# A graph network's first two stages: the order of loads in the first, of `total`, `add` and `low` in the second

## The chip, the cores and the metric

The kernel runs on one core of a Trainium2 chip. Its time is the device time of one execution, in microseconds. The core has a matrix engine (TensorE, PE), three engines for everything else (VectorE, DVE; ScalarE, ACT; GpSimd, POOL), and SyncE (SP), whose program here issues nearly all DMAs. Each engine runs its own program in order and waits on semaphores.

## The reference, cut to what matters

Four layers follow one another on x (8 x 2048 x 128), each behind a layer norm with relu, with a residual. The first, which the change touches, is a graph convolution with a normalised Laplacian; the later ones (attention, a recurrent layer, a perceptron with batch norms) are only moved in time.

```python
h = jnp.maximum(_layernorm(x, axis=-1), 0.0)
HW = jnp.einsum('bnf,fo->bno', h, W)
A_norm = jax.nn.relu((A + A.T) * 0.5)
D = jnp.sum(A_norm, axis=1)
d_inv_sqrt = jnp.where(D > 0, D_safe ** (-0.5), 0.0)
DAD = d_inv_sqrt[:, None] * A_norm * d_inv_sqrt[None, :]
out = jnp.einsum('nm,bmo->bno', jnp.eye(N) - DAD, HW)
x = x + jax.nn.relu(out)
```

## The kernel before, in words

**First stage** (`degrees`). It makes the degrees D and the layer norm's numbers of all of x. The symmetric matrix is read as 16 strips of its upper triangle, strip t being 16-t tiles of 128 x 128 wide, once from A (`up`) and once from its transpose (`lo`). x comes as 16 tiles of 512 KB. SP issues all loads in the sequence of the list `order` (lines 196 to 198): three tiles of x, and then behind each strip two more tiles while there are any, so that x is through with strip 6. VectorE works through the same list: of a strip it takes the diagonal tile (line 280) and adds the two halves (line 283), of a tile of x it takes statistics (line 287, eight instructions), and behind every fourth tile it aggregates four (line 293, 32 instructions) and gives them to GpSimd, which raises them to the power -0.5 (line 255). ScalarE applies relu to a strip and sums its rows (line 264), TensorE sums its columns (line 332, two passes for each 128 x 128 tile). When the list is done VectorE reduces the diagonal tiles (line 299, `dia`, wanted only far later), waits for ScalarE and TensorE, and works out `total`, `flag` and `safe` (lines 303 to 308); GpSimd raises `safe` to the power (line 258, `dinv`), and VectorE makes `gscale` and `gshift` of it (lines 317 and 318). The x tiles have a ring of eight buffers, so a load waits until the tile eight before it has been read. All engines meet between the stages.

**Second stage** (`laplacian`). The product is made in four chunks of 512 columns, each of 16 pieces (the matrix 128 rows deep); a piece is one of 64, numbered gp. Everything is split into a high and a low part, so TensorE does three products for each of 8 blocks of columns, 24 matmuls a piece (line 672). For a piece ScalarE first sums the rows of both loaded halves (`total`, line 460), VectorE then writes a mask and adds the halves (`add`, lines 563 and 564; on a piece that holds part of the diagonal also lines 569 and 571), ScalarE makes `a_hi` (`high`, line 470), and VectorE makes `a_lo` (`low`, lines 580 and 582). In the first chunk there are features as well, one strip of x a piece: ScalarE makes `g_hi` (line 476), VectorE a line (590) and then `g_lo` (596). `raw`, `a_hi`, `a_lo` and `mask` have three buffers. SP's program for each gp is: the two loads of piece gp, once `low`, the mask and `total` of piece gp-3 are done (line 407); the x tile (line 423); the store of mask gp-1, once it is made (line 411). ScalarE's is: features(gp), high(gp), total(gp+2). VectorE's is: features(gp), add(gp+1), low(gp). At gp = 17, 33 and 49 both then copy the last chunk's sums out (`finish`, lines 483 and 602) for TensorE's projection (line 686), which ScalarE reads (line 490) and behind which the next chunk starts. Layer norms of finished rows are worked in between.

Of the kernel before, what the change touches and what calls it, by code (L numbers as in the profile page):

```python
# [8 lines left out]
ALU = mybir.AluOpType  # L9
ACT = mybir.ActivationFunctionType  # L10
AX = mybir.AxisListType
# [3 lines left out]
T = N // P  # L15
# [73 lines left out]
class Program:  # L89
# [3 lines left out]
    def sem(self, name):  # L93
        self.live.append(self.nc.alloc_semaphore(name))
        return self.live[-1]
# [95 lines left out]
def degrees(prog, io, keep, up_d, lo_d, x_tiles, a_col, wc_t):  # L191
# [3 lines left out]

    order = [("x", 0), ("x", 1), ("x", 2)]
    for t in range(T):
        order += [("a", t)] + [("x", k) for k in (2 * t + 3, 2 * t + 4) if k < T]
    with ExitStack() as ctx:
        up = prog.sb(ctx, "d_up", [P, UPPER[T]])  # L200
        lo = prog.sb(ctx, "d_lo", [P, UPPER[T]])
# [7 lines left out]
        diag = prog.sb(ctx, "d_diag", [P, T, P])  # L209
# [11 lines left out]
        measured, powered, own = sem("measured"), sem("powered"), sem("own")  # L221
# [21 lines left out]
        @block.gpsimd  # L243
        def _(pool):
            pool.memset(ident[:, :], 0.0).then_inc(set_up, 1)
            pool.memset(ones[:, :], 1.0).then_inc(set_up, 1)
            pool.wait_ge(set_up, 2)
            pool.affine_select(out=ident[:, :], in_=ident[:, :], compare_op=ALU.not_equal, fill=1.0,
                               base=0, pattern=[[-1, P]], channel_multiplier=1).then_inc(set_up, 1)
            pool.memset(keep["halves"][:, :], -0.5).then_inc(set_up, 1)  # L250
            pool.memset(half[:, :], -0.5).then_inc(set_up, 1)
            pool.wait_ge(set_up, 5)
            for g in range(GROUPS):
                pool.wait_ge(measured, g + 1)
                pool.tensor_tensor(scale[:, g * GW:(g + 1) * GW], var[:, g * GW:(g + 1) * GW],
                                   half[:, g * GW:(g + 1) * GW], ALU.pow).then_inc(powered, 1)
            pool.wait_ge(own, 4)
            pool.tensor_tensor(keep["dinv"][:, :], small[:, 1], keep["halves"][:, :], ALU.pow).then_inc(powered, 1)

        @block.scalar  # L260
# [6 lines left out]
        @block.vector  # L267
        def _(dve):
            dve.wait_ge(set_up, 3)
            dve.wait_ge(wa_in, 32)  # L270
            for k in range(2):
                dve.tensor_scalar(wide_a[:, k], ones[:, 0:1].to_broadcast([P, P]), acol[:, k:k + 1],
                                  None, ALU.mult).then_inc(wa_wide, 1)
            dve.wait_ge(wa_summed, 3)
            dve.tensor_copy(keep["wa"][:, :, :], pw[:, 0:2 * D].rearrange("p (k f) -> p k f", f=D))
            dve.tensor_copy(keep["wacol"][:, :], pw[:, 2 * D:2 * D + 2])
            for kind, t in order:
                if kind == "a":
                    dve.wait_ge(a_in[t], 32)
                    dve.tensor_tensor(diag[:, t], up[:, UPPER[t]:UPPER[t] + P], ident[:, :],  # L280
                                      ALU.mult).then_inc(dia_own, 1)
                    dve.wait_ge(dia_own, t + 1)
                    dve.tensor_tensor(up[:, cut(t)], up[:, cut(t)], lo[:, cut(t)], ALU.add).then_inc(added, 1)
                    continue
                dve.wait_ge(x_in[t % XR], 16 * (t // XR + 1))
                for b in range(B):
                    last = dve.bn_stats(six[:, t * B + b], xt[:, t % XR, b])
                last.then_inc(stats_own, 1)
                if t % GT == GT - 1:
                    g = t // GT  # L290
                    dve.wait_ge(stats_own, t + 1)
                    for k in range(g * GW, (g + 1) * GW):
                        last = dve.bn_aggr(mv[:, k], six[:, k])
                    last.then_inc(stats_done, 1)
                    dve.wait_ge(stats_done, g + 1)
                    at = slice(g * GW, (g + 1) * GW)
                    dve.tensor_scalar(mean[:, at], mv[:, at, 0], -1.0, None, ALU.mult)
                    dve.tensor_scalar(var[:, at], mv[:, at, 1], EPS, None, ALU.add).then_inc(measured, 1)
            dve.tensor_reduce(keep["dia"][:, :], diag[:, :, :], AX.X, ALU.add).then_inc(own, 1)
            dve.wait_ge(relued, T)  # L300
            dve.wait_ge(columned, 1)
            total, safe, flag = small[:, 0], small[:, 1], small[:, 2]
            dve.tensor_scalar(total[:, 0:1], sym[:, 0:1], 1.0, None, ALU.mult)
            dve.tensor_tensor(total[:, 1:T], sym[:, 1:T], pc[:, 1:T], ALU.add).then_inc(own, 1)
            dve.wait_ge(own, 2)
            dve.tensor_scalar(flag, total, 0.0, None, ALU.is_equal).then_inc(own, 1)
            dve.wait_ge(own, 3)
            dve.scalar_tensor_tensor(safe, total, 0.5, flag, ALU.mult, ALU.add).then_inc(own, 1)
            dve.wait_ge(own, 4)
            dve.tensor_scalar(keep["ndeg2"][:, :], safe, -2.0, None, ALU.mult)  # L310
            dve.wait_ge(powered, GROUPS)
            dve.tensor_tensor(mean[:, :], mean[:, :], scale[:, :], ALU.mult).then_inc(own, 1)
            dve.wait_ge(powered, GROUPS + 1)
            dve.wait_ge(own, 5)
            wide = over(keep["dinv"][:, :], B)
            split = lambda a: a.rearrange("p (t b) -> p t b", b=B)
            dve.tensor_tensor(keep["gscale"][:, :, :], split(scale[:, :]), wide, ALU.mult)
            dve.tensor_tensor(keep["gshift"][:, :, :], split(mean[:, :]), wide, ALU.mult)
            dve.tensor_scalar(keep["nhd"][:, :], keep["dinv"][:, :], -0.5, None, ALU.mult)
# [17 lines left out]
def laplacian(prog, io, keep, x_tiles, w_d):  # L337
# [4 lines left out]
    with ExitStack() as ctx:  # L342
# [111 lines left out]
        def _(act):  # L454
# [51 lines left out]
                act.dma_start(io["h1"][t], normal(t)).then_inc(h_out, 16)  # L506

            total(0)
            total(1)
            for gp in range(PIECES):  # L510
                if gp < T:
                    features(gp)
                high(gp)
                total(gp + 2)
                if gp >= T and gp % T == FINISH:
                    finish(gp // T - 1)
                if gp >= T and gp % T in NORMALISE:
                    normalise(gp // T * CH - CH + NORMALISE.index(gp % T))
# [33 lines left out]
        def _(dve):  # L552
# [78 lines left out]
            for gp in range(PIECES):  # L631
                if gp < T:
                    features(gp)
                add(gp + 1)
                low(gp)
                if gp >= T and gp % T == FINISH:
                    finish(gp // T - 1)
                if gp >= T and gp % T in ADD:
                    join(gp // T * CH - CH + ADD.index(gp % T))
                if gp >= T and gp % T in SCORE:  # L640
                    score(gp // T * CH - CH + SCORE.index(gp % T))
# [1724 lines left out]
```

## Time and profile before

| | us |
|---|---|
| three runs | 3053.59, 3054.9, 3059.45 |
| their median | 3054.9 |
| the profiled execution | 3053.07 |
| its span, first to last instruction | 3051.3 |
| TensorE busy in it | 2760.7 (90%) |
| VectorE busy | 1654.6 (54%) |
| ScalarE busy | 1329.8 (44%) |
| GpSimd busy | 171.8 (6%) |

The first stage lies between 0 and 83 us of the span, the second between 83 and 521. A row of the timeline has the start in us, the time of the instruction or merged run, the engine (SPq is the issue of a DMA by SP, not its transfer), line, operation, output and inputs by their names in the program, shapes and count; in brackets stands how long the engine was idle before it and what ended that. Names are cut by the profiler: `l_g_lo` is the second stage's g_lo. Instructions of one engine overlap by about 0.1 us, so where one starts says more of the pace than its length.

### The profile page before, as it was taken

How to read it: one execution, taken by the hardware profiler on the slowest of the kernel's cores; microseconds unless marked ns; L12 is line 12 of the kernel's file. 1: busy time of each engine (PE TensorE's matmuls, PEld its weight loads, DVE VectorE, ACT ScalarE, POOL GpSimd, SP SyncE). 2: the span in 40 equal slices, each digit the busy share in tenths (PEclk: the TensorE clock that was granted, in tenths of full speed). 3: DMA queues.
4: the chain of work that ended last, by engine and by line, in shares of the span. 5: the costliest groups of instructions: out<-in, count | busy, mean ns of one | idle time of the engine just before them, and what ended most of it. 6: DMA issues, size and time to landing. Idle time of an engine off the chain costs nothing. (4 is left out here: it accounts for less than half of the span.)

```text
span 3051.3 us, 38519 instructions
## 1 busy us (share of the span) xinstructions
PE 2760.7 (90%) x14565; PEld 2329.3 (76%) x14565; DVE 1654.6 (54%) x3177; ACT 1329.8 (44%) x2166; POOL 171.8 (6%) x97
## 2 busy tenths in 40 slices
PE   6799997899999859999999996898989868999987
PEld 6578887899999848888877875777777747778743
DVE  8766764677777633113322124888887863331245
ACT  2765554566665622112211113666767663221235
POOL 2000111000010000000000000001010000000000
PEclk9999997999999969999999998999999988999998
DMA  8554544222223153124321123011212125321258
GB/s 345 176 155 163 178 162 158 89 68 71 70 83 84 45 171 113 53 67 144 111 73 62 56 66 138 15 42 28 83 28 56 28 79 191 97 93 49 86 203 294
DMA packets 240804, 326.17 MB, mean 107 GB/s; under 512 B 13648, under 2 KB 154992, under 8 KB 235888
## 3 DMA queue, kind: packets, MB, share of 16 engines
q1 hardware_dynamic: 237168, 311.25, 31.6%
q10 hardware_dynamic: 3456, 12.58, 1.0%
q8 instruction: 105, 1.72, 0.2%
q14 instruction: 75, 0.61, 0.1%
HBM read 227.17 MB, written 96.62 MB: 106 GB/s over the span
## 5 line engine op out<-in xcount | busy, mean ns | idle before, releaser
L986 PE MATMUL l_acc<-l_a_hi,l_g_hi 128*128 128x512 f32 x1536 | 602.8, 392 | 39.5 <-DVE l_g_lo L917 30.3
L986 PE MATMUL l_acc<-l_a_lo,l_g_hi 128*128 128x512 f32 x1536 | 599.7, 390 | 0.0
L986 PE MATMUL l_acc<-l_a_hi,l_g_lo 128*128 128x512 f32 x1536 | 599.4, 390 | 0.0
L909 DVE TENSOR_TENSOR l_a_lo<-l_raw,l_a_hi 128x512 fp32r<-128x512 f32 x192 | 132.7, 691 | 762.8 <-ACT l_a_hi L859 762.8
L1400 PE MATMUL n_acc<-n_hb,n_p 128*128 128x129 f32 x4096 | 472.4, 276 | 24.9 <-DVE n_p L1329 19.7
L859 ACT ACTIVATE l_a_hi<-l_raw 128x512 fp32r<-128x512 f32 x192 | 121.2, 631 | 846.0 <-PE l_acc L986 820.0
L1400 PEld LDWEIGHTS n_acc<-n_hb,n_p 128*128 128x128 f32 x4096 | 464.4, 192 | 29.0 <-issue 15.4
L986 PEld LDWEIGHTS l_acc<-l_a_hi,l_g_hi 128*128 128x128 f32 x1536 | 289.7, 189 | 101.6 <-DVE l_g_lo L917 30.6
L1981 ACT ACTIVATE r_gate<-r_ps,r_bias 128x512 f32<-128x512 f32 (+2 forms) x504 | 296.7, 637 | 111.5 <-PE r_ps L2122 79.1
L1329 DVE SCALAR_TENSOR_TENSOR n_p<-n_e,n_cols,c_mT 128x2048 f32<-128x2048 f32 x128 | 296.7, 2346 | 89.4 <-ACT n_e L1293 70.9
L986 PEld LDWEIGHTS l_acc<-l_a_lo,l_g_hi 128*128 128x128 f32 x1536 | 289.6, 189 | 61.5 <-issue 1.4
L986 PEld LDWEIGHTS l_acc<-l_a_hi,l_g_lo 128*128 128x128 f32 x1536 | 289.6, 189 | 60.2
L1293 ACT ACTIVATE n_e<-n_row,n_cols 128x2048 f32<-128x2048 f32 x128 | 261.6, 2088 | 13.4 <-DVE n_p L1329 11.0
L672 PE MATMUL l_acc<-l_a_hi,l_g_hi 128*128 128x512 f32 x512 | 201.4, 393 | 21.7 <-DVE l_a_lo L580 20.2
L672 PE MATMUL l_acc<-l_a_lo,l_g_hi 128*128 128x512 f32 x512 | 200.2, 391 | 0.0
L672 PE MATMUL l_acc<-l_a_hi,l_g_lo 128*128 128x512 f32 x512 | 200.2, 391 | 0.0
L2108 PE MATMUL r_ps<-r_hx_hi,r_w_hi 128*128 128x512 f32 (+2 forms) x376 | 141.4, 376 | 17.7 <-ACT r_gate L1981 13.3
L2108 PE MATMUL r_ps<-r_hx_lo,r_w_hi 128*128 128x512 f32 (+2 forms) x376 | 138.8, 369 | 0.0
L2108 PE MATMUL r_ps<-r_hx_hi,r_w_lo 128*128 128x512 f32 (+2 forms) x376 | 138.5, 368 | 0.0
L2122 PE MATMUL r_ps<-r_st_hi,r_w_hi 128*128 128x512 f32 (+2 forms) x288 | 109.9, 382 | 27.0 <-DVE r_st_lo L2057 27.0
L672 PEld LDWEIGHTS l_acc<-l_a_hi,l_g_hi 128*128 128x128 f32 x512 | 96.7, 189 | 44.6 <-issue 25.0
L460 ACT ACTIVATE l_raw<-l_raw 128x512 f32<-128x512 f32 x128 | 79.5, 623 | 103.1 <-DMA l_raw<-in_adjT_dram 103.0
(240 smaller groups left out, 3802.9 us busy)
## 6 DMA issues: line engine op xcount, KB each, us to landing
l_raw<-in_adjT_dram SPq DMA_DIRECT2D x256, 256.0 KB, 2.8
l_raw<-in_rows_dram SPq DMA_DIRECT2D x64, 256.0 KB, 2.9
l_hraw<-h SPq DMA_DIRECT2D x32, 512.0 KB, 3.5
z<-l_res SPq DMA_DIRECT2D x64, 256.0 KB, 2.7
m_z<-z SPq DMA_DIRECT2D x16, 1024.0 KB, 5.3
l_xt<-in_x_dram SPq DMA_DIRECT2D x30, 512.0 KB, 3.4
d_xt<-in_x_dram SPq DMA_DIRECT2D x16, 512.0 KB, 18.4
n_hb<-h SPq DMA_DIRECT2D x8, 1024.0 KB, 6.1
```

The costliest lines, as they stand in the source:

```text
L460: last = act.activation(raw[:, gp % R, k], raw[:, gp % R, k], ACT.Copy, accum_out=parts[:, k, gp % T, gp // T:gp // T + 1])
L672: last = pe.matmul(acc[:, b], lhs[:, s, b * D:(b + 1) * D], rhs[:, gp % R], start=(s == 0 and lhs is g_hi and rhs is a_hi), stop=(s == T - ...
L859: act.activation(a_hi[:, gp % RING], raw[:, gp % RING], ACT.Copy).then_inc(a_high, 1)
L909: dve.tensor_tensor(a_lo[:, gp % RING], raw[:, gp % RING], a_hi[:, gp % RING].bitcast(F32), ALU.subtract).then_inc(a_low, 1)
L986: last = pe.matmul(acc[:, b], lhs[:, s, b * D:(b + 1) * D], rhs[:, gp % RING], start=(s == 0 and lhs is g_hi and rhs is a_hi), stop=(s == ...
L1293: act.activation(e[:, j % DEPTH], row[:, b.par], ACT.Relu, bias=cols[:, b.par, 1, j:j + 1], scale=cols[:, b.par, 2, j:j + 1]).then_inc(rai ...
L1329: dve.scalar_tensor_tensor(pr[:, j % DEPTH].rearrange("p (c i) -> p c i", i=P), e[:, j % DEPTH].rearrange("p (c i) -> p c i", i=P), cols[: ...
L1400: last = pe.matmul(acc[:, k, o:o + D + 1], pr[:, j % DEPTH, t * P:(t + 1) * P], hb[:, b.par, j], start=(j == 0 and o == 0), stop=(j == T - 1),
L1981: act.activation(gate[k][:, g, 0:size], ps[k][:, g, 0:size], ACT.Tanh if g == 2 else ACT.Sigmoid, bias=bias[:, 2, units[n].p - 1, g:g + 1] ...
L2108: last = pe.matmul(halves_of(ps[k][:, g, 0:size], unit, unit.length), wg, runs_of(h[k], unit.runs, unit.length), start=(m == 0), stop=(q = ...
L2122: last = pe.matmul(ps[k][:, g, 0:size], w[:, 1, p - 1, g * D:(g + 1) * D], h[k][:, 0:size], start=False, stop=(m == 2), skip_group_check=n ...
```

## The change

In the first stage the list `order` has one tile of x behind each of the strips 0 to 12, where it had two behind each of the strips 0 to 5 and one behind strip 6. The reduction of the diagonals stands behind `safe`, and the counts of the semaphore `own` are shifted to fit. In the second stage ScalarE's `total(1)` stands behind `high(0)` and no longer ahead of the loop, and VectorE does `low(gp)` ahead of `add(gp+1)` in all 64 pieces.

```diff
     for t in range(T):
-        order += [("a", t)] + [("x", k) for k in (2 * t + 3, 2 * t + 4) if k < T]
+        order += [("a", t), ("x", t + 3)] if t + 3 < T else [("a", t)]
...
-            pool.wait_ge(own, 4)
+            pool.wait_ge(own, 3)
...
-            dve.tensor_reduce(keep["dia"][:, :], diag[:, :, :], AX.X, ALU.add).then_inc(own, 1)
             dve.wait_ge(relued, T)
             dve.wait_ge(columned, 1)
...
+            dve.wait_ge(own, 1)
+            dve.tensor_scalar(flag, total, 0.0, None, ALU.is_equal).then_inc(own, 1)
             dve.wait_ge(own, 2)
-            dve.tensor_scalar(flag, total, 0.0, None, ALU.is_equal).then_inc(own, 1)
+            dve.scalar_tensor_tensor(safe, total, 0.5, flag, ALU.mult, ALU.add).then_inc(own, 1)
             dve.wait_ge(own, 3)
-            dve.scalar_tensor_tensor(safe, total, 0.5, flag, ALU.mult, ALU.add).then_inc(own, 1)
-            dve.wait_ge(own, 4)
+            dve.tensor_reduce(keep["dia"][:, :], diag[:, :, :], AX.X, ALU.add).then_inc(own, 1)
             dve.tensor_scalar(keep["ndeg2"][:, :], safe, -2.0, None, ALU.mult)
...
             total(0)
-            total(1)
             for gp in range(PIECES):
                 if gp < T:
                     features(gp)
                 high(gp)
+                if gp == 0:
+                    total(1)
                 total(gp + 2)
...
             for gp in range(PIECES):
                 if gp < T:
                     features(gp)
+                low(gp)
                 add(gp + 1)
-                low(gp)
```

## Rows read from the trace of the kernel before

**Rows 1.** Timeline, end of the first stage: the last steps before `gscale`

```profile
60.09 5.43 POOL L255 TENSOR_TENSOR d_scale<-d_var,d_half 128x32 f32<-128x32 f32 x1 [6.90 <-DVE d_var L298]
...
62.94 15.52 PE L332 MATMUL d_pc<-k_ones,d_lo 128*128 128x1 f32 x72 [1.59 <-ACT d_lo L264]
...
70.34 2.28 DVE L299 TENSOR_REDUCE k_dia<-d_diag 128x16 f32<-128x2048 f32 x1
...
79.29 2.90 POOL L258 TENSOR_TENSOR k_dinv<-d_small,k_halves 128x16 f32<-128x16 f32 x1 [13.78 <-DVE d_small L308]
...
82.23 0.29 DVE L317 TENSOR_TENSOR k_gscale<-d_scale,k_dinv 128x128 f32<-128x128 f32 x1 [2.57 <-POOL k_dinv L258]
```

**Rows 2.** Timeline of VectorE, first stage: strips 4 and 10, tile 15, strip 7

```profile
41.48 0.29 DVE L280 TENSOR_TENSOR d_diag<-d_up,k_ident 128x128 f32<-128x128 f32 x1 [0.56 <-DMA d_lo<-in_lo_dram]
...
55.82 1.64 DVE L287 BATCH_NORM_STATS2 d_six<-d_xt 128x6 f32<-128x128 f32 x8
...
57.49 2.22 DVE L293 BATCH_NORM_AGGREGATE d_mv<-d_six 128x2 f32<-128x6 f32 x32
...
60.23 1.36 DVE L283 TENSOR_TENSOR d_up<-d_up,d_lo 128x1152 f32<-128x1152 f32 x1
...
65.98 0.29 DVE L280 TENSOR_TENSOR d_diag<-d_up,k_ident 128x128 f32<-128x128 f32 x1 [0.38 <-DMA d_lo<-in_lo_dram]
```

**Rows 3.** Timeline, opening of the second stage, to TensorE's first product

```profile
90.40 2.13 DVE L590 TENSOR_SCALAR l_y<-l_xt,k_gscale,k_gshift 128x128 f32<-128x128 f32 x8
90.40 0.63 ACT L460 ACTIVATE l_raw<-l_raw 128x512 f32<-128x512 f32 x1 [1.83 <-DMA l_raw<-in_adjT_dram]
...
94.92 1.22 DVE L596 SCALAR_TENSOR_TENSOR l_g_lo<-l_y,l_g_hi 128x1024 fp32r<-128x1024 f32 x1 [2.39 <-ACT l_g_hi L476]
...
97.85 0.68 DVE L580 TENSOR_TENSOR l_a_lo<-l_raw,l_a_hi 128x512 fp32r<-128x512 f32 x1
...
98.68 0.76 PE L672 MATMUL l_acc<-l_a_hi,l_g_hi 128*128 128x512 f32 x1 [20.23 <-DVE l_a_lo L580]
```

**Rows 4.** Timelines of VectorE, SP and ScalarE: g_lo(4) to g_lo(6), then g_lo(15)

```profile
118.17 1.23 DVE L596 SCALAR_TENSOR_TENSOR l_g_lo<-l_y,l_g_hi 128x1024 fp32r<-128x1024 f32 x1 [0.96 <-ACT l_g_hi L476]
119.31 0.42 DVE L563 TENSOR_SCALAR l_mask<-l_raw 128x512 uint8<-128x512 f32 x1
119.65 0.68 DVE L564 TENSOR_TENSOR l_raw<-l_raw 128x512 f32<-128x512 f32 x1
...
119.80 0.43 SPq L411 DMA_DIRECT2D mT<-l_mask  x1
...
120.25 0.69 DVE L582 SCALAR_TENSOR_TENSOR l_a_lo<-l_raw,l_a_hi 128x512 fp32r<-128x512 f32 x1
...
120.97 0.33 SPq L407 DMA_DIRECT2D l_raw<-in_rows_dram  x1
...
126.04 0.63 ACT L460 ACTIVATE l_raw<-l_raw 128x512 f32<-128x512 f32 x1 [1.21 <-DMA l_raw<-in_adjT_dram]
...
130.56 1.22 DVE L596 SCALAR_TENSOR_TENSOR l_g_lo<-l_y,l_g_hi 128x1024 fp32r<-128x1024 f32 x1 [1.34 <-ACT l_g_hi L476]
...
183.38 1.23 DVE L596 SCALAR_TENSOR_TENSOR l_g_lo<-l_y,l_g_hi 128x1024 fp32r<-128x1024 f32 x1 [0.78 <-ACT l_g_hi L476]
```

**Rows 5.** Timelines at the end of chunk 0: low(16), piece 19's load, the projection

```profile
187.37 0.69 DVE L582 SCALAR_TENSOR_TENSOR l_a_lo<-l_raw,l_a_hi 128x512 fp32r<-128x512 f32 x1
...
188.09 0.33 SPq L407 DMA_DIRECT2D l_raw<-in_rows_dram  x1
...
196.08 8.93 PE L686 MATMUL l_acc<-l_w,l_ut 128*128 128x128 f32 x64 [4.08 <-ACT l_ut L483]
```

**Rows 6.** Timelines at the end of chunk 1: piece 35's load, the projection

```profile
286.24 0.33 SPq L407 DMA_DIRECT2D l_raw<-in_rows_dram  x1
...
293.00 7.41 PE L686 MATMUL l_acc<-l_w,l_ut 128*128 128x128 f32 x64 [0.90 <-ACT l_ut L483]
```

**Rows 7.** Windows: stretch, length, TensorE busy (instructions), granted clock, DMA share, GB/s

```profile
196.00:197.00 1.00, 0.92 (x4) 0.50 0.23 66
```

## The prediction

> **What bounds the kernel now.** I read the timeline of the first stage first, then the opening of the second, then one piece of its steady first chunk, then the ends of the chunks; all the change touches lies before 490 us, and what comes later moves as a whole. In the first stage the reader is to see two engines in a row: TensorE's last 72 passes (two for each of 36 column sums) run without a break from 62.94 to 78.46, and only then VectorE's short chain and GpSimd's power of 2.90 can go; the reduction of the diagonals (2.28) is over at 72.6 and costs nothing where it stands [rows 1]. VectorE and the loads are both full before that: strips 4 and 10 begin on VectorE exactly when their second half lands [rows 2]. In the second stage TensorE waits until 98.68 for the first `a_lo` [rows 3]. Then, in chunk 0, it is not TensorE that sets the pace but a ring of three buffers: 11.86 us for two pieces, 5.93 each (65.21 us over 11 steps from 118.17 to 183.38) [rows 4]. TensorE alone needs 5.44: from the end of the projection at 205.0 to 292.1 it does the 16 pieces of chunk 1 in 87.1 [rows 5, 6]. Chunks 1 to 3 are TensorE's, save at their ends, where the projection waits for ScalarE's copies, which stand in its program behind `total` of piece 19 (35, 51): 4.08 us at the end of chunk 0, 0.90 at the end of chunk 1 [rows 5, 6], and much the same at chunk 2's.
>
> **First stage, order of loads.** I count loads in units of 128 KB: strip t is 16-t, a tile of x is 4. Before, strip 4 is complete after 114 units (41.48) and strip 10 after 185 (65.98), so 0.345 us a unit [rows 2]. After the change strip 8 is complete after 152: 41.48 + 38 x 0.345 = 54.6. From there VectorE is never free: strip 8 takes 0.32 + 1.15 (strip 7's add frees it after 1.28, and each strip is 0.135 less), tile 11 with the third aggregation 4.10 (from 55.82 to 59.92), so 60.15; strips 9 to 12 take 4.53 (four diagonals of 0.32, adds of 1.01, 0.88, 0.74 and 0.61), tiles 12 to 14 1.55 each, tile 15 and the last aggregation 4.0 [rows 2]: 73.35. Before, that aggregation was over at 59.9. It matters, because GpSimd's last group power takes 5.43 and starts 0.2 later [rows 1]: 73.6 to 79.05, and the power for `dinv` is queued behind it on POOL, 79.05 to 81.95, with 0.04 to `gscale`. TensorE for its part gains: its work comes earlier, VectorE ends the strips near 75.5, TensorE near 76.4 instead of 78.46, and `safe` is there at 77.2, where it waits for POOL. So `gscale` starts at 82.0 instead of 82.23: **-0.2**. I bound it by the two ends: TensorE's chain alone gives 76.4 + 0.75 + 2.90 = 80.05 (-2.2); strip 8 landing 1.5 later gives +1.3. SP's own waits for a free x buffer don't come in: by the same count tile 15 is issued near 51 and tile 7 read near 40.
>
> **Diagonal sums put off.** The 2.28 us move behind `safe`, 77.2 to 79.5, and the two short instructions behind them (0.2 and 0.3) end by 79.9. The power of 2.90 is their cover, until 81.95 [rows 1]. Cost 0; with the old place it would be 2.3 late now. One wait fewer in number stands ahead of POOL, nothing else changes.
>
> **Opening of the second stage.** `total(1)` stood ahead of ScalarE's features and waited for piece 1 until 90.40 [rows 3]. Now features(0) waits for x tile 0 alone, loaded between piece 0 and piece 1. The trace doesn't show its landing; it is 90.40 at the latest (VectorE reads it then), and half-way to piece 0's 87.25 is 88.8. Then `g_hi` ends at 91.9, but VectorE's own line (90.40 + 2.14) only lets `g_lo` start at 92.55 instead of 94.92, so I take 92.55 for any landing up to 89.3 and 93.8 for the latest. `low(0)` is now right behind it, 1.14 later at 93.7, with `add(1)` after it; before it came at 97.85, and TensorE started 0.83 behind it [rows 3]. TensorE starts at 94.5: **-4.15** (between -3.0 and -4.2).
>
> **What the ring gives back.** In a steady piece g_lo starts at 118.17, the mask at +1.14, the sum at +1.48, `low` at +2.08, its end lets SP issue piece 7 at +2.80; `total` runs 5.07 after that, and 4.52 later comes the next-but-one g_lo [rows 4]. After the change `low` is at +1.14 and ends at +1.83, and that alone would take 0.97 out of two pieces. But SP is one line: piece(k), features(k), store_mask(k-1), piece(k+1). The mask whose store stands ahead of that piece was made in the same iteration ahead of `low`; now it is made behind it, from +1.74 to +2.16. Its store is issued at 2.23, and the rows 0.37 later, at +2.60 instead of +2.80 (0.33 for an issue after a wait, 0.43 else [rows 4]). So two pieces cost 11.86 - 0.20 = 11.66, one 5.83, still above 5.44. With the two rings starting at g_lo(2) = 103.9 and g_lo(3) = 110.0 (the same steps from 92.55), g_lo(15) is at 110.0 + 6 x 11.65 = 179.9 instead of 183.38, low(15) at 181.0, and TensorE, starved from about piece 7, ends the chunk near 187.5 instead of 192.0.
>
> **End of chunk 0.** The projection doesn't wait for TensorE but for total(19), and so for piece 19, which needs low(16) and now also the stores behind it. g_lo(14) at 173.8 is 4.0 earlier and piece 17 4.2 (-4.0 -0.2). `low(16)` starts 0.6 behind total(17) instead of 1.07 (186.30 to 187.37 [rows 5]), but then the mask, its store and the load of x (0.37 + 0.47) stand between it and piece 19: rows at its end + 1.24 instead of + 0.03. Sum: -4.2 -0.45 +1.2 = **-3.5**, projection at 192.6.
>
> **Ends of chunks 1 and 2.** Here nothing was late but the same chain: low(30), piece 33, total(33), low(32), piece 35 (286.24), total(35), copies, projection at 293.00 [rows 6]. TensorE drives the start of it, so there is nothing to win. Piece 33 is now held by mask 31 and its store, +0.8; low(32) comes 0.45 nearer to total(33), +0.35 in all; the mask, the store and x stand ahead of piece 35, +1.2. **+1.55** at each of the two ends, +3.1. Within the chunks the ring has slack: the tightest, low(31), comes near 281.5, and TensorE wants it at 286.6. The end of chunk 3 has no `total` behind it: 0.
>
> **Sum:** -0.2 -3.5 +3.1 = -0.6. The profiled execution took 3053.07 (span 3051.3 and 1.8 around it), so 3052.5; the median of the three runs is 3054.9, and the same step gives **3054.3**.
>
> **The clock at the wider gaps.** At the end of chunk 0 TensorE is idle for 4.08 us and the granted clock is 0.50 in the first microsecond after (1.2 GHz), and the projection takes 8.93 where chunk 1's takes 7.41 behind a gap of 0.90 [rows 5 to 7]. The gaps at chunks 1 and 2 grow to 2.5, between these rows. I take the nearer one, no fall; the other end is 1.5 each. The Trainium skill, "TensorE: Matmul & The Clock Gate", section "HAM oscillation — how this bites in real kernels", says that waits between bursts of matmuls throw the engine back to half clock and that this is paid anew each time. By that rule the two ends would cost 3.0 more; the trace agrees at 4.08 and not at 0.90.
>
> **Rivals.** (A) The held loads don't matter: landing is set by the transfers ahead, and a load issued 0.8 to 1.2 later lands as before. For it: landing times in a shared queue vary with what is ahead. Against it: at every chunk end `total` starts when its load lands. Then -0.2 -4.3 = -4.5: 3050.4. (B) Slower: the clock falls at both wider gaps; it decides from an idle time somewhere between 0.90 and 4.08. -0.6 + 3.0 = +2.4: 3057.3. (C) The first stage keeps TensorE's whole gain, because the loads run ahead of my interpolation and the last aggregation ends by 71.5: -2.2 instead of -0.2: 3052.3. (D) The reorder doesn't do what it says, features(0) finds x only at 90.40: +1.1, 3055.4.
>
> **How the numbers follow.** Forecast 0.50, A 0.16, B 0.14, C 0.10, D 0.10. A measurement of this kernel can tell about 0.2% from no change, 6.1 us; no case reaches that alone. The runs shown spread by 5.9 us. So the range takes A's and B's times and 1.5 us of spread at either end, 3049.5 to 3059. Beyond 6.1 us faster lie only A with C (0.05), beyond 6.1 slower B with D and a hold I didn't see (0.07).
>
> **What would show it.** POOL's last group power from 73.6, and `dinv` directly behind it; TensorE's first product at 94.5; SP's stores of the mask each directly ahead of a piece; g_lo every 5.83 in chunk 0; projections at 192.6, and behind gaps of 2.5 at chunks 1 and 2. The prediction is wrong if `total(19)` moves by much less or more than 3.5, or if the gaps at chunks 1 and 2 stay near 0.9.

## The result: slower by 0.56%, and the profile after

| | kernel before | changed kernel |
|---|---|---|
| median of four runs each, us | 3055.67 (3053.59 to 3059.45) | 3073.71 (3070.17 to 3076.90) |
| ratio, 95% interval | | 1.0056 [1.0042, 1.0069] |
| profiled execution, us | 3053.07 | 3070.17 |
| its span | 3051.3 | 3068.4 |
| start of projection 0 | 196.08 | 193.56 |
| start of projection 1 | 293.00 | 297.32 |
| start of projection 2 | 388.49 | 401.69 |
| start of projection 3 | 482.83 | 501.00 |

The forecast was 3054.3 with a range to 3059. The change costs 18.0 us in the medians and 17.1 in the profiled executions. The four projections tell where: the first comes 2.5 earlier, the second 4.3 later, the third 13.2, the fourth 18.2. Of the 3.5 forecast for the first, 2.5 is there; the loss lies in chunks 1, 2 and 3, and each has its own.

The page of the changed kernel, its engines' busy time (us, share of the span, instructions). Beside the table of before it shows hardly any more work: TensorE 2762.7 against 2760.7, VectorE 1654.4 against 1654.6. Nearly all of the loss is waiting.

```profile
span 3068.4 us, 38519 instructions
...
PE 2762.7 (90%) x14565; PEld 2330.5 (76%) x14565; DVE 1654.4 (54%) x3177; ACT 1331.7 (43%) x2166; POOL 170.2 (6%) x97
```

The timeline of the changed kernel at the end of its first stage, answering to [rows 1]. GpSimd's last group power now starts at 73.03, its next instruction is `dinv` directly behind it (73.03 + 5.43 = 78.46), and the reduction of the diagonals lies beside them. The scale is ready at 81.35.

```profile
73.03 5.43 POOL L255 TENSOR_TENSOR d_scale<-d_var,d_half 128x32 f32<-128x32 f32 x1 [7.82 <-DVE d_var L298]
...
76.67 2.29 DVE L309 TENSOR_REDUCE k_dia<-d_diag 128x16 f32<-128x2048 f32 x1
...
78.42 2.90 POOL L258 TENSOR_TENSOR k_dinv<-d_small,k_halves 128x16 f32<-128x16 f32 x1
...
81.35 0.29 DVE L317 TENSOR_TENSOR k_gscale<-d_scale,k_dinv 128x128 f32<-128x128 f32 x1 [2.12 <-POOL k_dinv L258]
```

The opening of the second stage and one steady piece of chunk 0 in the changed kernel, answering to [rows 3, 4]. ScalarE's features wait only for the x tile (88.82), g_lo(0) comes at 92.11 instead of 94.92, and TensorE starts at 94.09 instead of 98.68. In the steady piece `low` stands ahead of the mask, and SP issues the mask's store (L411) directly ahead of the next piece's load (L407).

```profile
88.82 3.19 ACT L476 ACTIVATE l_g_hi<-l_xt,k_gshift,k_gscale 128x128 fp32r<-128x128 f32 x8 [1.28 <-DMA l_xt<-in_x_dram]
...
92.11 1.23 DVE L597 SCALAR_TENSOR_TENSOR l_g_lo<-l_y,l_g_hi 128x1024 fp32r<-128x1024 f32 x1 [0.62 <-ACT l_g_hi L476]
...
94.09 0.76 PE L673 MATMUL l_acc<-l_a_hi,l_g_hi 128*128 128x512 f32 x1 [18.21 <-DVE l_a_lo L581]
...
115.11 1.22 DVE L597 SCALAR_TENSOR_TENSOR l_g_lo<-l_y,l_g_hi 128x1024 fp32r<-128x1024 f32 x1 [0.38 <-ACT l_g_hi L476]
116.25 0.68 DVE L583 SCALAR_TENSOR_TENSOR l_a_lo<-l_raw,l_a_hi 128x512 fp32r<-128x512 f32 x1
...
116.85 0.42 DVE L564 TENSOR_SCALAR l_mask<-l_raw 128x512 uint8<-128x512 f32 x1
...
117.30 0.33 SPq L411 DMA_DIRECT2D mT<-l_mask  x1
...
117.73 0.36 SPq L407 DMA_DIRECT2D l_raw<-in_rows_dram  x1
...
180.73 1.23 DVE L597 SCALAR_TENSOR_TENSOR l_g_lo<-l_y,l_g_hi 128x1024 fp32r<-128x1024 f32 x1 [1.19 <-ACT l_g_hi L476]
```

The projections of chunks 0 to 2 in the changed kernel, answering to [rows 5, 6], and the clock at the second of them (windows: stretch, length, busy time of PE, PEld, DVE, ACT, POOL, then the granted clock, DMA share and GB/s), answering to [rows 7]:

```profile
193.56 9.39 PE L687 MATMUL l_acc<-l_w,l_ut 128*128 128x128 f32 x64 [5.16 <-ACT l_ut L483]
...
297.32 8.75 PE L687 MATMUL l_acc<-l_w,l_ut 128*128 128x128 f32 x64 [4.06 <-ACT l_ut L483]
...
401.69 9.44 PE L687 MATMUL l_acc<-l_w,l_ut 128*128 128x128 f32 x64 [4.76 <-ACT l_ut L483]
```

```profile
297.00:298.00 1.00, 0.68 (x3) 0.68 (x4) 0.00 (x0) 1.00 (x3) 0.00 (x0) 0.50 0.00 0
```

**Where the time went.** From one projection's start to the next it was 96.92, 95.49 and 94.34 before and is 103.76, 104.37 and 99.31 now. Each step splits into the projection itself, the chunk's 16 pieces, and the gap ahead of the next projection:

| lost, us | projection longer | 16 pieces longer than 87.1 | gap wider | sum |
|---|---|---|---|---|
| chunk 1 | 0.46 (9.39 - 8.93) | 3.2 (90.3) | 3.16 (4.06 - 0.90) | 6.8 |
| chunk 2 | 1.34 (8.75 - 7.41) | 3.8 (90.9) | 3.76 (4.76 - 1.00) | 8.9 |
| chunk 3 | 2.03 (9.44 - 7.41) | 2.9 (90.0) | 0 | 5.0 |

So three things add to 20.7: TensorE starves inside the chunks (it waits for `a_lo` and takes each piece later), 9.9; the gaps, 6.9; the projections at a lower clock, 3.8. With the 2.5 won in chunk 0 that makes the 18.2 of projection 3. The forecast had 3.1 for the gaps and nothing for the other two.

### The profile page after: what moved, and what is told of

Read it like the earlier page. It is cut to its first block and busy times, and to the rows that moved or that the text cites. A ratio compares the mean times of both kernels' runs of the same rounds, so it can differ in the third digit from the quotient of the medians.

```text
span 3068.4 us, 38519 instructions
## 1 busy us (share of the span) xinstructions
PE 2762.7 (90%) x14565; PEld 2330.5 (76%) x14565; DVE 1654.4 (54%) x3177; ACT 1331.7 (43%) x2166; POOL 170.2 (6%) x97
## 5 line engine op out<-in xcount | busy, mean ns | idle before, releaser
L1982 ACT ACTIVATE r_gate<-r_ps,r_bias 128x512 f32<-128x512 f32 (+2 forms) x504 | 297.8, 639 | 108.6 <-PE r_ps L2123 76.2
L2109 PE MATMUL r_ps<-r_hx_hi,r_w_hi 128*128 128x512 f32 (+2 forms) x376 | 142.0, 378 | 16.9 <-ACT r_gate L1982 12.5
```

The lines of the kernel that those rows point to most:

```text
L1982: act.activation(gate[k][:, g, 0:size], ps[k][:, g, 0:size], ACT.Tanh if g == 2 else ACT.Sigmoid, bias=bias[:, 2, units[n].p - 1, g:g + 1] ...
L2109: last = pe.matmul(halves_of(ps[k][:, g, 0:size], unit, unit.length), wg, runs_of(h[k], unit.runs, unit.length), start=(m == 0), stop=(q = ...
```

## The theory: a closed loop of three pieces

The pieces of chunks 1 to 3 do more than turn: at pieces 2, 5, 8 and 11 of a chunk VectorE joins a finished strip and takes its statistics, one piece later ScalarE normalises it, and one piece after that VectorE scores it. The order of the work on the two engines ties these together. Both kernels show the loop in their timelines; the kernel before first, from low(26) to low(29), VectorE, GpSimd and ScalarE:

```profile
254.75 0.69 DVE L582 SCALAR_TENSOR_TENSOR l_a_lo<-l_raw,l_a_hi 128x512 fp32r<-128x512 f32 x1 [4.57 <-ACT l_a_hi L470]
255.36 1.22 DVE L623 TENSOR_TENSOR l_xt<-l_hn,k_wa 128x1024 f32<-128x1024 f32 x1
...
260.27 0.42 DVE L563 TENSOR_SCALAR l_mask<-l_raw 128x512 uint8<-128x512 f32 x1
...
261.81 1.22 DVE L611 TENSOR_TENSOR l_y<-l_y,l_xt 128x1024 f32<-128x1024 f32 x1
...
265.81 1.77 POOL L170 TENSOR_TENSOR l_ln_scale<-l_ln_var_eps,l_ln_half 128x8 f32<-128x8 f32 x1 [15.57 <-DVE l_ln_var_eps L159]
...
268.32 0.49 ACT L182 ACTIVATE l_hn<-l_y,l_ln_shift,l_ln_scale 128x128 f32<-128x128 f32 x1 [1.57 <-POOL l_ln_shift L172]
...
271.98 0.63 ACT L470 ACTIVATE l_a_hi<-l_raw 128x512 fp32r<-128x512 f32 x1 [0.47 <-ACT l_hn L182]
...
272.71 0.69 DVE L582 SCALAR_TENSOR_TENSOR l_a_lo<-l_raw,l_a_hi 128x512 fp32r<-128x512 f32 x1 [4.57 <-ACT l_a_hi L470]
```

The same loop in the changed kernel:

```profile
256.13 0.69 DVE L583 SCALAR_TENSOR_TENSOR l_a_lo<-l_raw,l_a_hi 128x512 fp32r<-128x512 f32 x1 [5.34 <-ACT l_a_hi L470]
256.74 0.42 DVE L564 TENSOR_SCALAR l_mask<-l_raw 128x512 uint8<-128x512 f32 x1
...
257.68 1.22 DVE L624 TENSOR_TENSOR l_xt<-l_hn,k_wa 128x1024 f32<-128x1024 f32 x1
...
263.18 0.42 DVE L564 TENSOR_SCALAR l_mask<-l_raw 128x512 uint8<-128x512 f32 x1
...
268.12 1.95 POOL L170 TENSOR_TENSOR l_ln_scale<-l_ln_var_eps,l_ln_half 128x8 f32<-128x8 f32 x1 [16.50 <-DVE l_ln_var_eps L159]
...
270.47 0.49 ACT L182 ACTIVATE l_hn<-l_y,l_ln_shift,l_ln_scale 128x128 f32<-128x128 f32 x1 [0.39 <-POOL l_ln_shift L172]
...
274.86 0.69 DVE L583 SCALAR_TENSOR_TENSOR l_a_lo<-l_raw,l_a_hi 128x512 fp32r<-128x512 f32 x1 [5.34 <-ACT l_a_hi L470]
275.61 0.50 PE L673 MATMUL l_acc<-l_a_hi,l_g_hi 128*128 128x512 f32 x1 [1.11 <-DVE l_a_lo L583]
```

Read it as a circle: low(26), score, low(27), join and statistics, GpSimd's power, ScalarE's normalise, high(29) behind it on ScalarE, low(29), and low(29) is where the next score starts. No step has slack but VectorE's wait for `high`, and that wait ends with the circle itself. Before, one `add` stood in the circle (260.27, between score and join) and the other in VectorE's wait of 4.57; behind `low`, both stand in it (256.74 and 263.18). The circle takes 17.96 before (254.75 to 272.71) and 18.73 after (256.13 to 274.86): 0.94 for mask and sum (0.34 and 0.60 from start to start), less 0.16 between the start of GpSimd's power and ScalarE's first normalise (2.51 before, 2.35 after).

TensorE wants three pieces in 16.32, 5.44 from one to the next. So both kernels lose against TensorE in every such round, 1.6 before and 2.4 after, and live on the lead with which a chunk starts. Before, the lead lasts: low(29) starts 2.9 ahead of TensorE's piece 29 (275.61), low(30) 1.9 ahead of piece 30 (281.05). After it is gone: TensorE began piece 23 at 240.88 and would want piece 29 at 273.5, and low(29) starts at 274.86.

17.96 and 18.73 are the rounds without the diagonal. On a piece that holds part of the diagonal `add` has two more instructions; these pieces are 20 to 23, 40 to 43 and 60 to 63. The exchange brings a second `add` into the circle, and with it more of these, so the longest round takes 20.5 in chunks 1 and 2 and 19.7 in chunk 3, where before it takes 18.7. Three rounds together, in each chunk:

| from low to low, us | before | changed | grown |
|---|---|---|---|
| chunk 1, low(20) to low(29) | 54.65 | 57.99 | 3.3 |
| chunk 2, low(36) to low(45) | 54.68 | 58.86 | 4.2 |
| chunk 3, low(52) to low(61) | 54.66 | 57.14 | 2.5 |

This accounts for the starvation of each chunk. Counted from the end of the projection ahead, low(30), low(46) and low(62) start 4.2, 4.8 and 3.1 later than before (78.36, 78.94 and 78.07 against 74.16, 74.15 and 74.98). Before, they start 1.89, 1.89 and 1.07 ahead of TensorE; where it waits, it starts 0.74 behind them, so 1.15, 1.15 and 0.33 are to spare. That leaves 3.1, 3.6 and 2.8, and the pieces took 3.2, 3.8 and 2.9 longer.

This is **LOOP**. The second part, **HOLD**, is the one that the prediction has: SP issues the mask's store ahead of the next load, and so the load that the last `total` ahead of ScalarE's copies waits for leaves later. The rows at the end of chunk 1 separate the two. Kernel before: low(30), the load of piece 33, its total, low(32), and the total of piece 35, whose load is [rows 6]:

```profile
279.16 0.69 DVE L582 SCALAR_TENSOR_TENSOR l_a_lo<-l_raw,l_a_hi 128x512 fp32r<-128x512 f32 x1
...
279.87 0.33 SPq L407 DMA_DIRECT2D l_raw<-in_rows_dram  x1
...
283.21 0.63 ACT L460 ACTIVATE l_raw<-l_raw 128x512 f32<-128x512 f32 x1 [3.24 <-DMA l_raw<-in_adjT_dram]
...
285.52 0.68 DVE L582 SCALAR_TENSOR_TENSOR l_a_lo<-l_raw,l_a_hi 128x512 fp32r<-128x512 f32 x1
...
290.64 0.63 ACT L460 ACTIVATE l_raw<-l_raw 128x512 f32<-128x512 f32 x1 [2.98 <-DMA l_raw<-in_adjT_dram]
```

Changed kernel, the same four, then the mask's store, piece 35's load and its total:

```profile
281.31 0.68 DVE L583 SCALAR_TENSOR_TENSOR l_a_lo<-l_raw,l_a_hi 128x512 fp32r<-128x512 f32 x1
...
283.12 0.33 SPq L407 DMA_DIRECT2D l_raw<-in_rows_dram  x1
...
286.40 0.63 ACT L460 ACTIVATE l_raw<-l_raw 128x512 f32<-128x512 f32 x1 [2.75 <-DMA l_raw<-in_adjT_dram]
...
288.36 0.69 DVE L583 SCALAR_TENSOR_TENSOR l_a_lo<-l_raw,l_a_hi 128x512 fp32r<-128x512 f32 x1 [2.97 <-ACT l_a_hi L470]
...
289.42 0.33 SPq L411 DMA_DIRECT2D mT<-l_mask  x1
...
290.33 0.37 SPq L407 DMA_DIRECT2D l_raw<-in_rows_dram  x1
...
294.97 0.63 ACT L460 ACTIVATE l_raw<-l_raw 128x512 f32<-128x512 f32 x1 [4.25 <-DMA l_raw<-in_adjT_dram]
```

low(30) is 2.15 later; that is LOOP, less the earlier start (low(20) is 1.19 earlier, and the three rounds grow by 3.34). Then the load behind it is held 1.10 more (0.71 to 1.81 behind low), low(32) comes 0.35 nearer to its total, piece 35's load is held 1.25 more (0.72 to 1.97), and its flight is 0.24 longer: with 0.06 less for the first flight, 2.18 in all; that is HOLD, which the prediction put at 1.55. At the end of chunk 2 it is 2.7 (from low(46) to the projection 16.67 against 13.93). Together 4.33; the projection moved by 4.32.

Rivals were: that the starvation follows from the falls of the clock and the wide gaps, and so is HOLD too; that VectorE as a whole has too much to do; and that something in the first stage or in ScalarE's new order did it.

## The experiments

Times of a run are compared with those of the kernel before on the same chip: 3056.76 for the first four runs, 3055.44 for the next four, 3055.53 for the last four. One stretch of the traces shows chunks 1 to 3 alone, from the end of projection 0 to the end of projection 3. It is steadier than the whole time, since what follows it takes 2557 to 2567 whatever the kernel:

| | us |
|---|---|
| before | 285.1 |
| changed | 305.4 |
| VectorE's order alone | 305.5 |
| changed, diagonals in their old place | 305.6 |
| changed, stores later | 298.9 |
| changed, ScalarE's copies first | 297.8 |
| dose in the loop | 299.0 |
| dose beside the loop | 285.5 |
| the six others, all with the old order in chunks 1 to 3 | 285.1 to 285.9 |

### The change without VectorE's order, and VectorE's order alone

```diff
                 if gp < T:
                     features(gp)
-                low(gp)
                 add(gp + 1)
+                low(gp)
```

> The changed kernel with VectorE's order put back (add(gp+1) ahead of low(gp) in all pieces); the first stage's new loads, the late diagonal sums and the late total(1) stay. Theory LOOP: in chunks 1 to 3 VectorE, GpSimd and ScalarE go round a closed loop once in three pieces (score, low, residual and statistics, power, normalise, high, low), 17.96 us before and 18.73 after, where TensorE wants 16.4; the new order puts add into it twice. Theory HOLD: the mask's store ahead of the next piece's load is what costs. Both expect this kernel at or below the old one: loop 17.96, no gap over 1.1 us at the ends of chunks 1 and 2, 3051 to 3055. Theory ELSEWHERE (the loads or the first stage's end disturb what follows) expects it near 3070.

The second is the kernel before with the same lines the other way round, and nothing else of the change.

> The kernel before with low(gp) ahead of add(gp+1) in all pieces and nothing else. LOOP and HOLD: the whole loss is here, 3074 to 3079 (the changed kernel's loss without the 0.9 us of the first stage and most of the 3.7 of the opening). ELSEWHERE: within 3 us of 3056.

Measured: without VectorE's order 3052.53, ratio 0.9983 [0.9974, 0.9992], projection 1 at 290.29 behind a gap of 1.61 (1.1 at most was expected), the loop 17.98. VectorE's order alone 3077.60, ratio 1.0064 [1.0050, 1.0078], the loop 18.73, projection 1 at 298.73 behind a gap of 3.96. So the loss belongs to that one exchange of two lines, all of it; the other edits together win 4.2.

### VectorE's order in chunk 0 only

```diff
                     features(gp)
-                low(gp)
+                if gp < T:
+                    low(gp)
                 add(gp + 1)
+                if gp >= T:
+                    low(gp)
```

> The changed kernel with low ahead of add in the first chunk's 16 pieces alone, the old order in the other 48. LOOP: the loop has its 17.96 back and the ends of chunks 1 and 2 their gaps of about 1; 3051 to 3054, against the first run it shows what the swap is worth where TensorE is starved by the ring. HOLD by itself expects the same, since no store is held in chunks 1 to 3 any more. A loss left over (above 3060) would say that chunk 0 costs too.

Measured: 3052.38, ratio 0.9985 [0.9976, 0.9994]; the loop 17.98, TensorE's start 93.48, projection 1 at 291.75 behind a gap of 1.13. The exchange is harmless in chunk 0, where there is no score and no join, and harms only where the loop runs. But it brings nothing there either: 3052.38 against 3052.53 with the old order everywhere, though TensorE starts 1.5 earlier.

### The mask's store one piece later on SP

```diff
                 if gp == 2:
                     sp.dma_start(wsb[:, :], w_d).then_inc(w_in, 16)
-                if gp:
-                    store_mask(gp - 1)
+                if gp > 1:
+                    store_mask(gp - 2)
...
+            store_mask(PIECES - 2)
             store_mask(PIECES - 1)
```

> The changed kernel, with each mask's store issued one piece later, behind the load that it stood ahead of; VectorE's new order stays. It takes the hold away and leaves the loop. LOOP: three pieces still take 18.7, TensorE is starved in chunks 1 to 3 as before; only the gaps at the chunk ends shrink by the held 0.8 to 1.5 each: 3064 to 3070. HOLD: all comes back, 3050 to 3055.

Measured: 3063.02, ratio 1.0020 [1.0011, 1.0029], a microsecond below the lower end given. low(32) starts at 286.73 and piece 35's load at 287.45: 0.72 again instead of 1.97. The gap at projection 1 is 1.83, that at projection 2 is 2.04, and the loop still takes 18.75. Against the kernel before on its own chip it is 6.3 slower where the changed kernel is 18.0, 11.7 less; above the old order (3052.53) 10.5 remain. Not all of the 11.7 is shown to be the held loads: the two medians are from different chips, and by the traces the stretch of chunks 1 to 3 is 6.5 shorter (298.9 against 305.4), with 0.8 more won ahead of it. In this stretch the gaps and the clock behind them shrink; TensorE's waits inside the chunks do not (7.7 against 7.5 in sum). Those are the loop's alone.

### A dose of VectorE work inside the loop, and the same dose beside it

```diff
+            def ballast(t):
+                bal_own.step(t)
+                for _ in range(2):
+                    bal_own.link(dve.tensor_scalar(bal8[:, :], g_hi[:, 0, 0:CW].bitcast(F32), 0.0, None,
+                                                   ALU.not_equal))
...
                 if gp >= T and gp % T in SCORE:
+                    ballast(gp // T * CH - CH + SCORE.index(gp % T))
                     score(gp // T * CH - CH + SCORE.index(gp % T))
```

> The kernel before with two dummy VectorE operations of the mask's form (128x512 to uint8, 0.42 us each by their rows, one waiting for the other) ahead of each of the 12 scores; nothing of the computation is changed. LOOP: they stand between low and the score's first product, in the closed loop of three pieces, so the loop lengthens from 17.96 by their 0.8 to 0.9 us, to 18.7 to 18.9, TensorE's slack of 2.0 at piece 30 is used up, and the kernel takes 3064 to 3072 (8 to 16 over the kernel before; more at the upper end if a chunk end widens and the clock falls there). If what counted were only the order (which operation is ahead of low), or only VectorE's free time, which is above a fifth of the span, 0.8 us would be hidden: within 2 of the kernel before.

The lines that declare `bal8` and `bal_own` are not shown. In the other kernel the call stands ahead of low(gp) at the pieces of NORMALISE, where ScalarE normalises.

> The same two dummy operations, as often, but ahead of low of the piece before, where VectorE stands idle 4.57 us for ScalarE's high: the same VectorE work beside the loop instead of in it. LOOP: the loop stays at 17.96 to 18.0 and the time within 2 of the kernel before (3053 to 3058). If VectorE's sum of work were what binds, it would take as much as the kernel with the ballast in the loop, 3064 or more.

The loop with the dose in it, VectorE's timeline:

```profile
258.39 0.69 DVE L584 SCALAR_TENSOR_TENSOR l_a_lo<-l_raw,l_a_hi 128x512 fp32r<-128x512 f32 x1 [4.57 <-ACT l_a_hi L471]
259.00 0.88 DVE L623 TENSOR_SCALAR l_bal<-l_g_hi 128x512 uint8<-128x512 f32 x2
...
277.25 0.69 DVE L584 SCALAR_TENSOR_TENSOR l_a_lo<-l_raw,l_a_hi 128x512 fp32r<-128x512 f32 x1 [3.23 <-ACT l_a_hi L471]
```

And with it beside the loop:

```profile
257.74 0.69 DVE L584 SCALAR_TENSOR_TENSOR l_a_lo<-l_raw,l_a_hi 128x512 fp32r<-128x512 f32 x1 [3.63 <-ACT l_a_hi L471]
...
269.50 0.87 DVE L623 TENSOR_SCALAR l_bal<-l_g_hi 128x512 uint8<-128x512 f32 x2
...
275.68 0.69 DVE L584 SCALAR_TENSOR_TENSOR l_a_lo<-l_raw,l_a_hi 128x512 fp32r<-128x512 f32 x1 [3.63 <-ACT l_a_hi L471]
```

Measured: inside, the loop takes 18.86 and the kernel 3068.89, ratio 1.0045 [1.0031, 1.0060], 13.5 over the kernel before; beside it, 17.94 and 3055.66, ratio 0.9996 [0.9987, 1.0006]. The same instructions, as often, on the same engine: 12 x 0.9 = 10.8 us of work cost nothing in VectorE's wait, which shrinks from 4.57 to 3.63, and 13.5 in the circle. This settles, without the exchange of the two lines, that it is the loop and not VectorE's load.

### ScalarE's copies ahead of its total

```diff
                 high(gp)
-                total(gp + 2)
                 if gp >= T and gp % T == FINISH:
                     finish(gp // T - 1)
+                total(gp + 2)
```

Made on the kernel with the new order in chunk 0 only:

> The kernel with the new order of VectorE's add and low in chunk 0 only, and besides with ScalarE's copies of the finished chunk (the four even planes) ahead of its total of two pieces on, at the first pieces of a chunk, instead of behind it. HOLD: the copies were late because they stood behind a total that waits for a load held on SP behind a mask store; ahead of it they wait for TensorE's sums alone. The gap ahead of projection 0 shrinks from 5 to 1.5 or less, no clock level is lost behind it (projection 0 7.4 instead of 9 or more), and the ends of chunks 1 and 2 stay under 1.5. Time 3044 to 3049. If the load is what is late and its total holds only what stands behind, the gap closes but the first piece of the next chunk is late instead, and the time stays at 3050 to 3053.

And on the changed kernel:

> The changed kernel (new order in every chunk) with the same move on ScalarE. LOOP and HOLD together: the three gaps at chunk ends (5.16, 4.06, 4.76) and the clock's fall behind them go, worth 3 to 4 in chunk 0 and 4 to 5 at each of the ends of chunks 1 and 2; the loop stays at 18.7 and costs its 10: time 3058 to 3063, loop 18.7 to 18.8. If the loop's loss were itself a consequence of the falls of the clock at the ends, it would go too: 3046 to 3052.

Measured: 3049.09 (3044 to 3049 expected), ratio 0.9978 [0.9968, 0.9988], and 3061.54, ratio 1.0022 [1.0012, 1.0032]. In the second the gaps ahead of projections 1 and 2 shrink from 4.06 and 4.76 to 0.53 and 0.63, both projections take 7.38, and TensorE still waits inside the chunks, as at 479.64 (1.56 for `a_lo`); the loop takes 18.72. So the new order in chunks 1 to 3 costs 12.5 (3061.54 against 3049.09; 12.6 by the stretch of chunks 1 to 3) with hardly a gap and no fall of the clock at chunks 1 and 2, and that is LOOP; the rival that the starvation only follows from the clock falls.

In chunk 0 the expectation was missed: in the first kernel the gap shrank only to 3.72 and ended with VectorE's copies, which stood behind an `add` for a load in the same way, and the projection took 10.12; in the second it shrank to 3.23, and the projection took 9.01.

What the copies win in the first kernel they win at the end of chunk 0. In chunks 1 to 3 they close the gaps (1.13 and 1.61 with the new order in chunk 0 only), but the stretch stays at 285.3 (285.9): the chunks start with less lead, and now even the loop of 17.96 catches TensorE (it waits 0.49 at 277.26 and 1.12 at 467.50, where the kernel before never waits for `a_lo` in these chunks).

### VectorE's copies ahead of its add as well, and the store later besides

The edit is against the first kernel of the last experiment, with ScalarE's copies first and the new order in chunk 0 only.

```diff
                 if gp < T:
                     low(gp)
-                add(gp + 1)
+                if gp >= T and gp % T == FINISH:
+                    finish(gp // T - 1)
+                add(gp + 1)
                 if gp >= T:
                     low(gp)
-                if gp >= T and gp % T == FINISH:
-                    finish(gp // T - 1)
```

> The kernel with the new VectorE order in chunk 0 only and ScalarE's copies first, and besides VectorE's copies of the finished chunk (the four odd planes) ahead of its add and low at that piece. What is left of the gap ahead of projection 0 there, 3.72, ends with VectorE's copies, which stand behind an add that waits for the held load. HOLD: it shrinks to 1.0 or less, the clock stays at its upper level behind it and projection 0 takes 7.3 to 7.5 instead of 10.12, so projection 0 ends about 5 earlier: time 3043 to 3046, against 3049.1. If the following chunk is bound by its own loads again, the first products behind projection 0 wait instead and the time stays at 3048 to 3050.

> The same with each mask's store put behind the load of the piece after next on SP, as in the run that moved the stores. HOLD: with both engines' copies ahead of what waits for a load, nothing at a chunk's end depends on the held load any more, so the stores' place should bring little: within 1.5 of the kernel without it. If held loads still starve TensorE inside chunk 0 (its waits there of 0.5 to 1.3), it gains another 1 to 3.

Measured: 3045.87, ratio 0.9960 [0.9948, 0.9973], and with the store later 3043.75, ratio 0.9958 [0.9946, 0.9971]; 2.1 apart where 1.5 was expected, with intervals that overlap: the two can't be told apart. Both beat both kernels. The projections of the first of them:

```profile
188.56 7.38 PE L690 MATMUL l_acc<-l_w,l_ut 128*128 128x128 f32 x64 [1.40 <-issue]
...
283.39 7.30 PE L690 MATMUL l_acc<-l_w,l_ut 128*128 128x128 f32 x64
```

Projection 0 starts at 188.56 and takes 7.38 where it took 8.93 from 196.08, and TensorE goes into projection 1 without a gap. What the opening wins is kept only now, and the end of chunk 0 adds to it: projection 1 is 9.6 earlier than in the kernel before.

### The first stage alone, and the diagonals in their old place

The first is the kernel before with the three edits of the first stage; the second is the changed kernel with the reduction of the diagonals back ahead of the waits for `relued` and `columned`.

> The kernel before with the first stage's edits alone (one input tile per strip, diagonal sums behind, one wait fewer), the layer as before. The scale is ready at 81.35 plus or minus 0.4 instead of 82.23 and TensorE's first product of the layer comes 0 to 0.9 earlier than 98.68. By the recorded sum the first stage keeps 0.2 and the time is 3054 to 3056. If the earlier start is kept by the whole chain, 3053.5 to 3054.5; nothing here touches the loop or the chunk ends, so 3057 or more would speak against both theories.

> The changed kernel with the diagonal sums' reduction (2.29) back in its old place ahead of the sums of degrees. The recorded prediction says that it would be 2.3 late there now: the scale at 83.6. The rows of the changed kernel say otherwise: the reduction would run at about 74.9 to 77.2, in VectorE's idle 1.06 and behind, the four short operations would end by 78.0, and the last power of GpSimd holds dinv until 78.46 in any case. So the scale comes at 81.35 plus or minus 0.3 and the time is that of the changed kernel, 3070 to 3077.

Measured: first stage alone 3052.65, ratio 0.9994 [0.9982, 1.0006]: no difference that can be told, and less than the 3054 to 3056 given. The scale is ready at 81.75, but TensorE's first product comes at 99.05, not earlier: with the old order on ScalarE the features wait for piece 1's load and not for the scale. Diagonals in the old place 3071.57 of two runs (the changed kernel 3073.71 on another chip), and the timeline:

```profile
75.15 2.28 DVE L299 TENSOR_REDUCE k_dia<-d_diag 128x16 f32<-128x2048 f32 x1
...
78.72 2.90 POOL L258 TENSOR_TENSOR k_dinv<-d_small,k_halves 128x16 f32<-128x16 f32 x1
```

`dinv` starts at 78.72, right behind GpSimd's last power (73.33 + 5.43 = 78.76), and the scale comes at 81.66. Putting the diagonals off bought nothing.

## Why the prediction was wrong, point by point

- **First stage, order of loads: chain right, gain put too small.** Last power from 73.6, `dinv` directly behind it, scale at 82.0 forecast; 73.03, directly behind, 81.35 measured. Nine kernels with this first stage have the scale between 80.51 and 81.91, mean 81.09; four with the old one between 81.87 and 82.76, mean 82.22. So it gains 1.1 and not 0.2, and little of it reaches the end, as the run with it alone shows. Rival C (2.2) fell.
- **Diagonal sums: the forecast of 0 held, the sentence beside it did not.** "With the old place it would be 2.3 late now" counted the reduction as if `dinv` could start when `safe` is there. It can't: GpSimd's own last power holds it, until 79.05 by the prediction's paragraph on the loads and until 78.46 measured, and the run with the old place shows the scale at 81.66.
- **Opening: right.** g_lo(0) 92.55 and TensorE 94.5 forecast, 92.11 and 94.09 measured; x landed at 88.82 where half-way between two landings had been taken, 88.8. Rival D fell.
- **Ring in chunk 0: mis-sized by a little.** 5.83 for a piece forecast, 5.97 measured ((180.73 - 115.11) / 11), no better than before's 5.93. Store and load did move to +2.19 and +2.62 behind g_lo, as worked out (2.23 and 2.60). The rest of the ring gave it back; which part did was not tested. Over all traces this step is 5.91 to 5.97 in the five kernels with the old order in chunk 0 and 5.80 to 6.01 in the nine with the new one, so a gain of 0.1 from the order is not shown. g_lo(15) came at 180.73 instead of 179.9 and the projection at 193.56 instead of 192.6: 2.5 kept, where the sum had 3.5.
- **Ends of chunks 1 and 2: mechanism right, term short.** Held loads were put at 1.55 at each end and measure 2.18 at chunk 1 and 2.7 at chunk 2. The run with the stores later and the runs with the copies first confirm the mechanism. Rival A (held loads don't matter) fell.
- **"Within the chunks the ring has slack": this is the step that failed.** It named low(31) the tightest, 5.1 ahead of TensorE, and did not look at the pieces before it nor at what the slack does from one to the next. low(31) starts 5.8 ahead (280.70 against 286.49), but low(30) 1.9, low(29) 2.9 and low(62) only 1.1, and every three pieces 1.6 of the lead were used up already: 17.96 against 16.32, both to be read in the trace of before. A row for what the exchange does to a piece with a score was never drawn up; the steady piece that was, [rows 4], is of chunk 0, where an `add` behind `low` meets a wait. Missed: 9.9 of starvation.
- **The clock: rival B's mechanism came true, at gaps its sum didn't reach.** It assumed gaps of 2.5; LOOP and the longer hold together widened them to 4.06 and 4.76, and the granted clock there is 0.50, 1.2 GHz. Projections 1 and 2 took 8.75 and 9.44 instead of 7.41, 3.4 together where B had 3.0. The Trainium skill, "TensorE: Matmul & The Clock Gate", section "HAM oscillation — how this bites in real kernels", says that waits between bursts of matmuls throw the engine back to half clock each time; at these gaps the trace agrees (0.50 from 297 on). The section's own case has waits of about 3 to 5 us; it does not say that a gap of 2.5 costs the clock, as the prediction's "by that rule" has it, and the runs show both outcomes near 2.5 (see the last section).
- **The sum.** The -0.2 of the first stage is added to the -3.5 of chunk 0, though that already gives projection 0's start in full (192.6), and though the features wait for x (88.82) and not for the scale (81.35); it should not count. The range's lower end by its own rule is 3050.4 - 1.5 = 3048.9, where 3049.5 stands. Neither matters to the outcome: -0.6 forecast, +17.1 measured between the profiled executions. The difference of 17.7 is made of 1.2 less kept at projection 0 (2.5 for 3.7), 3.8 more in the gaps (6.9 for 3.1), 9.9 starvation and 3.8 clock, less 1.1 by which what follows projection 3 is shorter: 17.6.

Settled by runs: that VectorE's exchange alone causes the loss, that it does so in the loop and not by load (12.5 to 13.5), and that held loads widen the gaps and cost the clock besides (6.5 in the traces of chunks 1 to 3). Read from rows and not tested: the split of the loop's 0.77 into 0.94 and 0.16, and the share of the diagonal pieces. Left open: the rest of the 11.7 between the medians with and without held loads, and what in the ring of chunk 0 gave back the earlier load.

## What to carry to other kernels

Before an instruction is moved on a busy engine, ask of each place where it can stand whether the engine waits there; a wait is free room, and what is moved out of it enters the chain. Look for circles through several engines whose period is longer than that of the bound engine: such a kernel lives on a lead, and the slack to read is the least one over all rounds, along with how it shrinks from each to the next, not that of one piece. And what must follow a finished chunk should stand, on every engine, ahead of anything that waits for a load.

## What was not expected of the hardware

The granted clock did not follow the length of TensorE's last gap alone. Behind gaps of 0.39 to 1.83 no projection was slow (7.3 to 7.4); behind 3.23 and more each was (8.75 to 10.26). Between them both occur: after 2.60 the projection took 7.41, but after 2.47, in the same execution, 9.04:

```profile
299.12 7.41 PE L695 MATMUL l_acc<-l_w,l_ut 128*128 128x128 f32 x64 [2.60 <-ACT l_ut L484]
...
399.09 9.04 PE L695 MATMUL l_acc<-l_w,l_ut 128*128 128x128 f32 x64 [2.47 <-ACT l_ut L484]
```

This is the kernel with the dose in the loop. In that of the later stores the fall came behind a gap of 2.04. So a gap of two microseconds is already a risk, and which side it falls to is not read from the gap. And the first stage, the same in nine kernels, gave its last result at times 1.4 apart (80.51 to 81.91): a microsecond of it can't be judged from one profile.
